# Out projection over the whole count build with ScalarE evacuation, and transposes placed inside matrix products

**Trace summary.** How to read it: one execution, slowest core, us unless ns; L and a number is a source line. 1 busy time by engine, 2 the same in 40 slices (tenths; PEclk the granted TensorE clock), 3 DMA queues, 4 the chain that set the end, 5 groups by cost and what they waited for, 6 DMA issues and landing times.

```text
span 2199.0 us, 41128 instructions
## 1 busy us (share of the span) xinstructions
PE 2066.2 (94%) x16448; PEld 1422.3 (65%) x16448; DVE 1243.1 (57%) x2250; ACT 723.2 (33%) x1080; POOL 1007.1 (46%) x783
## 2 busy tenths in 40 slices
PE   7989999999999999979989999999999998967997
PEld 6555564564459877734545577748877887865665
DVE  6784555547577899956534622446555633374332
ACT  5243444435454454420130513312212220052332
POOL 3218777878774300035503962049334322333554
PEclk9999999999999999979999999999999999987999
DMA  4302333323156410150001021211111212476886
GB/s 160 89 20 56 88 93 76 88 71 103 23 165 137 131 53 21 54 160 20 20 0 51 25 75 37 88 39 54 46 41 41 65 20 63 149 305 174 153 154 106
DMA packets 128119, 182.14 MB, mean 83 GB/s; under 512 B 52065, under 2 KB 97256, under 8 KB 121678
## 3 DMA queue, kind: packets, MB, share of 16 engines
q1 hardware_dynamic: 111102, 150.87, 22.7%
q0 software_dynamic: 16848, 28.90, 7.9%
HBM read 120.82 MB, written 53.49 MB: 79 GB/s over the span
## 4 chain that ended last, share of the span: by engine, by line
PE 84%; DVE 7%; issue 3%; POOL 2%; ACT 2%; DMA 1%; DVEq 0%; SPq 0%; POOLq 0%; ACTq 0%
PE ps L494 20%; PE ps L497 20%; PE ps L496 20%; PE pt L717 4%; PE ps L699 3%; DVE RB L798 3%; PE pt L912 2%; PE pt L479 1%; PE pt L1155 1%; PE ps L1175 1%; PE ps L1174 1%; PE ps L1176 1%; PE ps L1206 1%; PE ps L1205 1%; PE ps L1204 1%
## 5 line engine op out<-in xcount | busy, mean ns | idle before, releaser
L494 PE MATMUL ps<-WR,RB 128*128 128x256 f16 (+2 forms) x2248 | 629.5, 280 | 6.4 <-DVE SR L1817 2.9
L497 PE MATMUL ps<-WR,RB 128*128 128x256 f16 (+2 forms) x2248 | 629.1, 280 | 0.0
L496 PE MATMUL ps<-WR,RB 128*128 128x256 f16 (+2 forms) x2248 | 628.9, 280 | 0.0
L1532 POOL DMA_INDIRECT edges_sorted<-SR x160 | 199.8, 1249 | 120.0 <-DVE SR L1922 57.4
L494 PE MATMUL ps<-RB,WR 128*128 128x512 f16 (+1 forms) x720 | 246.7, 343 | 8.0 <-DVE RB L446 7.4
L494 PEld LDWEIGHTS ps<-WR,RB 128*128 128x128 f16 x2248 | 219.9, 98 | 51.5 <-DVE RB L446 3.1
L497 PEld LDWEIGHTS ps<-WR,RB 128*128 128x128 f16 x2248 | 219.7, 98 | 42.2 <-issue 0.8
L496 PE MATMUL ps<-RB,WR 128*128 128x512 f16 (+1 forms) x720 | 246.5, 342 | 0.0
L497 PE MATMUL ps<-RB,WR 128*128 128x512 f16 (+1 forms) x720 | 246.3, 342 | 0.0
L496 PEld LDWEIGHTS ps<-WR,RB 128*128 128x128 f16 x2248 | 220.2, 98 | 39.6 <-issue 0.8
L1473 POOL TENSOR_TENSOR WR<-WR,units 128x3072 f32<-128x3072 f32 (+2 forms) x16 | 74.2, 4636 | 371.6 <-PE ps L494 317.5
(11 more groups left out here) (348 smaller groups left out, 4052.5 us busy)
## 6 DMA issues: line engine op xcount, KB each, us to landing
WR<-in_w_moe SPq DMA_DIRECT2D x64, 256.0 KB, 3.7
moe_split<-WR SPq DMA_DIRECT2D x128, 128.0 KB, 1.8
RB<-moe_split SPq DMA_DIRECT2D x8, 2048.0 KB, 15.2
WR<-in_w_mix SPq DMA_DIRECT2D x12, 1024.0 KB
WR<-in_w_mix SPq DMA_DIRECT2D x8, 1536.0 KB
RB<-in_x SPq DMA_DIRECT2D x18, 512.0 KB, 6.4
WR<-in_w_out SPq DMA_DIRECT2D x8, 1024.0 KB
RB<-counts SPq DMA_DIRECT2D x10, 640.0 KB, 4.9
```

Source lines behind the costliest of these rows:

```text
L494: m = nc.tensor.matmul(o, ah, bh, start=(k == 0), stop=False)
L496: nc.tensor.matmul(o, ah, bl, start=False, stop=False)
L497: m = nc.tensor.matmul(o, al, bh, start=False, stop=(k == n - 1))
L1532: g.indirect_dma_start(edges_d, bass.IndirectOffsetOnAxis(pos[:, t:t + 1], 0), rec[:, t, :], None).then_inc(e_moved, 16)
```

**Timings so far.**

| what | value |
|---|---|
| profiled execution, its own time | 2200.82 us |
| span of its trace | 2199.0 us |
| busy, share of the span: TensorE (PE) | 2066.2 us (94%) |
| busy: VectorE (DVE) | 1243.1 us (57%) |
| busy: ScalarE (ACT) | 723.2 us (33%) |
| busy: GpSimd (POOL) | 1007.1 us (46%) |
| chain that ended last | PE 84%, DVE 7%, issue 3%, POOL 2%, ACT 2%, DMA 1% |

**Reference program.**

```python
edge_index = jnp.stack([src, dst])
xn = _layernorm(x, axis=-1)
x = x + _L0_gnn_ref(xn, ...) + _L0_mix_ref(xn[None], ...)[0]   # mix ends: normed @ W_out + b_out
x = x + _L0_ffn_ref(_layernorm(x, axis=-1)[None], ...)[0]      # silu(gate) * up, then down
xn = _layernorm(x, axis=-1)
x = x + _L1_gnn_ref(xn, ...) + _L1_mix_ref(xn[None], ...)[0]   # gnn: rms norm with ln_weight, W_root, W_rel
# _L0_gnn_ref: h = x @ W.T + b;  out = segment_sum(norm[:, None] * h[col], row)
# _L1_gnn_ref: out = norm_x @ W_root + bias + per-relation means of norm_x @ W_rel
```

**Change tried.** The out projection's units now come node tile by node tile after the first four tiles, at a spacing of 3.25 steps; the last four run behind the build. ScalarE copies a unit's result out, and GpSimd adds the residual rows, reloaded into freed weight buffers, in the gather stage. The four weight quarters each have a buffer of their own. The gathered rows `G0` are loaded tile by tile as their tile's units end, in place of one load. Transposes of the norm before the feed-forward are issued in the middle of a gather or `ffn_up` product instead of behind it, and VectorE makes two low halves ahead of the feed-forward product. `down` waits for its own part of the hidden rows. The root weight's gain, scale and high half go from GpSimd to ScalarE, and the two relation weights lose their scaling pass, because the gain is scaled once.

```diff
-OUTS_AT = [5 * u // 2 + 1 for u in range(4 * NT)]
+OUTS_AT = [1 + 13 * u // 4 for u in range(4 * NT - 4)]
+OUTS = [(i, c) for c in range(4) for i in range(4)] + [(i, c) for i in range(4, NT) for c in range(4)]
...
# TensorE
                 if st in OUTS_AT:
-                    u = OUTS_AT.index(st)
-                    if u >= 2:
-                        pe.wait_ge(evac, T0 + u - 1)
-                    unit(pe, SLOT0["mix0_out"] + u // NT, u, out_bank(u), OT0h, OT0l, u % NT)
+                    out_unit(pe, OUTS_AT.index(st))
+            for u in range(4 * NT - 4, 4 * NT):
+                out_unit(pe, u)
...
+                for k in range(NT):                       # gather(i, c, beside)
+                    if T == T0:
+                        pe.wait_ge(rows_loaded[k], 32)
+                    if k == 4 and beside is not None:
+                        turn1(beside)
...
+                x, m = woven(ps[:, t % 4, 0:w], terms, 2, lambda: turn1(beside)) if beside else three(
+                    ps[:, t % 4, 0:w], terms)
...
             for u in range(9):
                 for h in range(2):
-                    ffn_up(u, h)
-                    if u < 3:
-                        turn1(4 + 2 * u + h)
-            pe.wait_ge(h_done, 9)
+                    ffn_up(u, h, 4 + 2 * u + h if u < 3 else None)
...
             def down(i):
                 n = SLOT0["ffn_down"]
+                pe.wait_ge(h_done, 7 + i // 4)
...
# ScalarE
+            def out_copy(u):
+                i, c = OUTS[u]
+                act.wait_ge(mm_done, TILE0["mix0_out"] + u + 1)
+                nc.scalar.activation(X[:, i, c * 256:c * 256 + 256], out_bank(u), ACT.Copy,
+                                     scale=1.0 / (OS0 * WS)).then_inc(evac, 1)
...
+                if st in OUTS_AT:
+                    out_copy(OUTS_AT.index(st))
+                if st == 6:
+                    quarter_high(act, 2)
+                if st == 14:
+                    quarter_high(act, 3)
+            for u in range(4 * NT - 4, 4 * NT):
+                out_copy(u)
...
+                if i < 4:                                 # in the loop over the norm before the root product
+                    act.wait_ge(w_loaded, 16 * 25)
+                    for k in (2 * i, 2 * i + 1):
+                        m = nc.scalar.activation(root_w[:, k], root_w[:, k], ACT.Copy, scale=lnw[:, k:k + 1])
+                    ach.link(m)
+                if i == 4:
+                    act.wait_ge(slot_begun, 24)
+                    nc.scalar.activation(wh[0][:, 0:KD * FF], wst[:, 0:KD * FF], ACT.Copy).then_inc(w_high, 1)
...
# GpSimd
                 if width == KD * FF:
                     split_gain(width)
-                if scale != 1.0:
+                elif scale != 1.0:
                     split_scale(width)
...
                 g.tensor_tensor(ATl[i % 2], t32, ATh[i % 2], ALU.subtract).then_inc(at_lo, 1)
+                pool.wait_ge(evac, TILE0["agg0"])
+                pool.wait_ge(x_back[i % 2], 16 * (i // 2) + 16)
+                r = rows_of(i)
+                x = X[0:r, i].rearrange("p (b n) -> p b n", b=2)
+                ch.link(g.tensor_tensor(x, x, xres[i % 2][0:r], ALU.add))
...
-                if i == 0:
-                    split_begin(24, KD * FF, WS)
-                if i == 1:
-                    split_gain(KD * FF)
-                if i == 3:
-                    split_scale(KD * FF)
-                if i == 5:
-                    split_high(0, KD * FF)
                 if i == 7:
+                    pool.wait_ge(w_high, 19)
                     split_low(0, KD * FF)
...
# the DMA queue
-            sp.wait_ge(mm_done, TILE0["agg0"])
...
-            sp.dma_start(G0, g0_d).then_inc(g_back, 16)
+            for i in range(NT):
+                sp.wait_ge(mm_done, TILE0["mix0_out"] + OUTS.index((i, 3)) + 1)
+                sp.dma_start(G0[:, :, i], g0_d[:, :, i]).then_inc(rows_loaded[i], 16)
...
# VectorE
-                if st in OUTS_AT:
-                    u = OUTS_AT.index(st)
-                    if u < NT:
-                        dve.wait_ge(xr_loaded[u], 32)
-                    dve.wait_ge(mm_done, TILE0["mix0_out"] + u + 1)
-                    x = X[:, u % NT, u // NT * 256:u // NT * 256 + 256]
-                    stt(x, out_bank(u), 1.0 / (OS0 * WS), x, ALU.mult, ALU.add).then_inc(evac, 1)
                 add_rows(st)
-                if st - 3 in (OUTS_AT[0], OUTS_AT[NT], OUTS_AT[2 * NT]):
-                    weights_low(dve, 17 + OUTS_AT.index(st - 3) // NT)
+                if st == 9:
+                    quarter_low(dve, 2)
+                if st == 17:
+                    quarter_low(dve, 3)
...
                 if u < 3:
                     low1(4 + 2 * u)
+                    low1(5 + 2 * u)
...
-                if u < 3:
-                    low1(5 + 2 * u)
```

More of the change, by code:

```diff
@@ L146, in build_program @@
         XTh, XTl = R0(0, F16, KD, NP), R0(20480, F16, KD, NP)
-        OT0h, OT0l = R2(0, F16, KD, NP), R2(20480, F16, KD, NP)
+        OT0h, OT0l = R2(0, F16, NT, KD, TN), R2(20480, F16, NT, KD, TN)
         X = R1(0, F32, NT, DIM, parts=TN)
@@ L153, in build_program @@
         wl = [WR(12288 + 12288 * s + 6144, F16, 3072) for s in range(2)]
+        tails = WR(12288, F16, 2, 2, 3072)[:, :, :, 2048:3072]
+        xres = [tails[:, s].bitcast(F32) for s in range(2)]
         z = [SR(5120 * s, F32, NP, parts=TN) for s in range(2)]
@@ L316, in build_program @@
         z_normed, z_gained = sem("z_normed"), sem("z_gained")
-        gb_loaded, g_hi, g_back = sem("gb_loaded"), sem("g_hi"), sem("g_back")
+        gb_loaded, g_hi = sem("gb_loaded"), sem("g_hi")
         g_saved = [sem(f"g_saved{r}") for r in range(4)]
@@ L337, in build_program @@
         b_loaded = sem("b_loaded")
-        xr_loaded = [sem(f"xr_loaded{i}") for i in range(NT)]
+        x_back = [sem("x_back0"), sem("x_back1")]
+        rows_loaded = [sem(f"rows_loaded{i}") for i in range(NT)]
         x_biased = sem("x_biased")
@@ L515, in gemm_nodes, with g_unit @@
                     m.then_inc(mm_done, 1)
-        def unit(pe, n, t, o, xh, xl, i):
+        def g_unit(pe, u):
+            T, n, at = TILE0["gnn0"] + u, SLOT0["gnn0"] + u // NT, slice(u % NT * TN, (u % NT + 1) * TN)
+            wait_ring(pe, T)
             pe.wait_ge(w_split, n + 1)
             Wh, Wl = (w[n % 2][:, 0:2048].rearrange("p (k n) -> p k n", k=KD) for w in (wh, wl))
-            at = slice(i * TN, (i + 1) * TN)
-            x, m = three(o, [(xh[:, k, at], xl[:, k, at], Wh[:, k], Wl[:, k]) for k in range(KD)])
-            if t % NT == 0:
+            x, m = three(ps[0:TN, T % 4, 0:256], [(XTh[:, k, at], XTl[:, k, at], Wh[:, k], Wl[:, k])
+                                                  for k in range(KD)])
+            if u % NT == 0:
@@ L524, in unit, with quarter @@
                 x.then_inc(slot_begun, 1)
             m.then_inc(mm_done, 1)
[L527 to L530, removed]
+        def quarter(c):
+            if c == 0:
+                return tails[:, 0], tails[:, 1]
+            if c == 3:
+                return (wst_h.rearrange("p (b n) -> p b n", b=2) for wst_h in (WR(8192, F16, 2048), WR(0, F16, 2048)))
+            return (w[c - 1][:, 0:2048].rearrange("p (b n) -> p b n", b=2) for w in (wh, wl))
@@ new lines, in quarter_high, with quarter_low @@
+        def quarter_high(act, c):
+            act.wait_ge(w_loaded, 16 * (SLOT0["mix0_out"] + c) + 16)
+            if c == 1:
+                act.wait_ge(slot_begun, SLOT0["mix0_out"])
+            if c >= 2:
+                act.wait_ge(mm_done, TILE0["mix0_out"])
+            hi, _ = quarter(c)
+            nc.scalar.activation(hi, wst[:, 0:2048].rearrange("p (b n) -> p b n", b=2), ACT.Copy,
+                                 scale=WS).then_inc(w_high, 1)
+        def quarter_low(dve, c):
+            dve.wait_ge(w_high, SLOT0["mix0_out"] + c - 1)
+            hi, lo = quarter(c)
+            nc.vector.scalar_tensor_tensor(lo, wst[:, 0:2048].rearrange("p (b n) -> p b n", b=2), WS, hi, ALU.mult,
+                                           ALU.subtract).then_inc(w_split, 1)
@@ new lines, in out_unit @@
+        def out_unit(pe, u):
+            i, c = OUTS[u]
+            if i == 0:
+                pe.wait_ge(w_split, SLOT0["mix0_out"] + c + 1)
+            if u >= 2:
+                pe.wait_ge(evac, TILE0["mix0_out"] + u - 1)
+            Wh, Wl = (w.rearrange("p b (k n) -> p b k n", k=4) for w in quarter(c))
+            x, m = three(out_bank(u), [(OT0h[:, i, k], OT0l[:, i, k], Wh[:, k // 4, k % 4], Wl[:, k // 4, k % 4])
+                                       for k in range(KD)])
+            if i == 0:
+                x.then_inc(slot_begun, 1)
+            m.then_inc(mm_done, 1)
@@ L932, in turn, with woven, part_of, gather @@
                     t.then_inc(turn_done, 1)
-            def gather(i, c):
+            def woven(o, terms, at, middle):
+                first, _ = part_of(o, terms[:at], True, False)
```

(108 more changed lines are left out.)

**Effect.** Change in run time: -0.91%.

The changed kernel takes 2180.51 us (median of four runs, 2175.35 to 2181.55) where the kernel before takes 2199.69 us: ratio 0.9909, 95% interval 0.9897 to 0.9921, so 19 us or 0.9% faster. The profiled executions have spans of 2178.4 and 2199.0 us, 20.6 us apart.

The account below looks back on a forecast made before the run. TensorE and VectorE were held full through most of the build, VectorE staying the limit at about 1.40 us a step. Gains of 10 (build, hand-over), 7 (transposes), 3 (down) and 4 (root weight) sum to 24 us: 2175 us, range 2161 to 2190.

Parts of the forecast that it names:

- the build and its hand-over: Count build up to the gather: evacuations off VectorE, less new work and late units, plus held clock; net gain 10 us.
- the feed-forward with the wait before the down product: Gather and feed-forward products: transposes inside products gain 7 us, waiting per tile before the down product 3 us.
- the root weight: Before the root product: moving some 12 us of weight work off busy GpSimd, while TensorE lacks 2.9 us, gains 4 us.
- the wait before the down product: Feed-forward: having the down product wait per tile gains 3 us.
- both limits: Count build: TensorE busy all 20 us and VectorE 18.3 at 900 to 920 us; VectorE alone paces after about 922 us.
- 98 steps gain 0.17 each, some 16 us: Count build: without 418 ns evacuations VectorE's step falls from 1.57 to about 1.40 us, for 98 of 118 steps.
- 4 for new work: Count build: the new quarter split ahead of it and ScalarE's waiting for units eat 4 us of the gain.
- the way to no gain: Build: ScalarE stuck behind units keeps steps at 1.57 us; late units and GpSimd adds delay the gather; later gains lost; 2203 us.
- the four late units: Behind the build: units of about 2.6 us each push the gather's first transposes back by some 5 us.
- a clock that holds: Build and hand-over: TensorE, idle less, keeps its granted clock, worth 3 us.

**Why the prediction came out as it did.**

The forecast was 2175 us, 24 us faster; 2180.5 was measured, 19 us faster. The direction and the total were right, but the terms were not, and the total came so near because their errors partly cancelled: the build and its hand-over were taken for 10 us and gave 3.3, the feed-forward with the wait before the down product was taken for 10 and gave 14.9, the root weight was taken for 4 and its stretch became 2.3 shorter.

**The main cause is the feed-forward.** With the transposes set inside the products, VectorE's low halves first and the down product waiting tile by tile, put alone into the kernel before, the stretch from the first norm transpose to the first addition behind the down product fell from 121.6 to 106.7 us, as in the whole change, and the kernel went from 2199.2 to 2189.7 us, half of the whole gain. Between the traces of these two kernels it is 11.3 us; of the rest of the 14.9, 1.7 us went to a clock that fell in the root product. Neither of the first two does it alone: with VectorE's order undone the changed kernel took 2192.4 us and TensorE waited 8.6 us for low halves, with the transposes put back behind the products it took 2189.3 and waited 7.4 us.

**The feed-forward's 10 us were mis-sized, by the clock.** The step "2.5 us of idle time in each of three 20 us stretches, together with clocks down to 0.88; I take 7 us", with 3 us more for the wait before the down product, counted little more than the waits. The waits in the kernel before are 7.4 us for low halves and 2.3 us for the hidden rows. The clock granted in those three stretches of 20 us was 0.91, 0.95 and 0.88, which leaves 0.26 x 20 = 5.2 us of full-speed time ungranted; after the change it is 1.00 throughout. 7.4 + 2.3 + 5.2 = 14.9 us, of which 0.3 us of wait stays: an estimate of 14.6, against 14.9 measured. The two levels are 2.4 and 1.2 GHz, so the rows mean that TensorE ran at the lower level for some ten of those 60 us, behind waits of about 2.5 us each. The Trainium skill (TensorE: Matmul & The Clock Gate, What's actually happening) describes these two levels and that idleness brings the lower one; this trace agrees: the matmuls of 512 columns start 0.43 us apart for some 3 us behind the wait that ends at 1138.0 us in the kernel before, and 0.22 us apart after that.

**The build: both limits were named, and the gain was too large.** The prediction held TensorE and VectorE both to be full, and that was so: in the kernel before 5 steps and 2 units take TensorE 7.94 us, 1.59 us a step, and VectorE made 51 steps in 80 us, 1.57 each, with its evacuations and weight splits. The runs show that neither relief does much alone: with ScalarE evacuating but the units at the old spacing the build took 177.2 us, with the units spread but VectorE evacuating 175.1, with both 170.0, and in the kernel before 179.5. Part of the way from 179.5 may be neither: the kernel before makes three weight splits of 2.3 us on VectorE within the build, the other three kernels make one of them ahead of it, and no run separates that. Together they bring the step down to VectorE's own 1.43 us (14 steps in 20 us). The forecast put it at 1.40, near enough; what failed is "98 steps gain 0.17 each, some 16 us", from which it took 4 for new work. 0.17 us is the evacuations' busy time, 418 ns each, spread over the steps. But in the kernel before every second evacuation lay between two additions, where VectorE would have waited 0.20 us for the first anyway; it cost 0.03 us there and 0.33 elsewhere. Put back on VectorE in the changed kernel, 36 evacuations made the build 5.1 us longer, not 15. What the forecast named as the way to no gain, ScalarE held up by the units so that a step stays at 1.57 us, did not come: VectorE waited 1.1 us for ScalarE's copies in 140. The build became 9.5 us shorter, and its start came 2.8 us later: ScalarE makes the second weight quarter's high half (1.90 us) ahead of clearing the count matrix, which VectorE waits for, and the stage before ended 1.0 us later in that trace (the five other runs with the changed kernel's start began the build at 775.3 to 778.7 us, against 775.9). At the end of the build 6.7 us were left of the 12 that were forecast.

**The hand-over: the loss was seen, the gain from the clock was not there.** The prediction charged 5 us for the four late units and credited 3 for a clock that holds. The way to the first gather product became 3.8 us longer (10.4 to 14.1). With all 40 units inside the build it was 10.3 us again, so the late units are the cause. The clock did hold at the end of the build, 1.00 where it had been 0.67, but there TensorE had been mostly waiting. As the gather begins it is at the lower level in both kernels: matmuls of 512 columns start 0.43 us apart for 4.2 us before and for 3.6 us after, and the stretch from there gained 0.4 us.

**The root weight: the wrong wait, nearly the right size.** Moving the weight work off GpSimd was forecast at 4 us, because GpSimd was busy for 19.2 of 20 us at 1260 to 1280 us while TensorE lacked 2.9. Those 2.9 us were not GpSimd's: they are one wait of TensorE for VectorE, and after the change it is 2.9 us still, as TensorE's fifth root product needs a PSUM bank that VectorE empties only behind the last norm tile's low half. What went are two waits for the normalised rows (2.2 us), which GpSimd's list had held up, and a gap of 0.9 us. Beside the kernel before the stretch is 2.3 us shorter; but behind the wait that stays the clock is 0.91 after the change where it was 1.00, some 1.8 us by the row. Beside the kernel with the feed-forward part alone, which has the same 0.91 there, the stretch is 4.0 shorter (142.6 to 138.6 us).

What stays open: the down product's own wait was not run alone. With the transposes put back behind the products, the three waits of 7.4 us are the old ones and the stretch is 5.4 us shorter than in the kernel before; 2.0 us of that are the waits for the hidden rows and 3.4 us a clock that fell less. Either of the other two parts undone costs 9.5 or 10.5 us of the stretch, and these do not add. Why the clock falls behind one wait and not behind another of the same length is not shown.

**What to carry to other kernels.**

- When two engines are both full, price a relief of each against the other's pace: here either alone left 175 to 177 us of a build of 179.5, and both together made 170.0. The Trainium skill (Perfetto Trace Analysis, Optimization Strategy) advises interleaving regimes whose most-contended engine differs, and this case agrees, as the units now run through the stretch that VectorE alone had paced (at 920 to 940 us TensorE is busy for 19.3 us of 20 where it was for 16.2); but work pushed past the end of such a stretch has to keep out of the next chain's links.
- A TensorE wait costs what the row of waits says and, where the clock falls behind it, more: here 7.4 us of waits came with 5.2 us of clock in one kernel and with 1.8 in another. Take both from the windows, read whom a wait is for before pricing it (the 2.9 us beside a full GpSimd were VectorE's), and place what an engine's next product needs ahead of that engine's own follow-up work, on every engine in the chain.
- An instruction's busy time is not its price: one that falls into a wait of its own engine is nearly free.

**What the runs showed of the hardware that was not expected.**

Two additions of VectorE in a row, the second waiting for the first's semaphore, start 0.68 us apart for 0.48 us of work; an independent instruction of 0.42 us between them makes it 0.73 us.

The same waits do not always bring the same clock. In the kernel before three waits of about 2.5 us lie in stretches with granted clocks of 0.91, 0.95 and 0.88; with the transposes put back into the changed kernel there are the same 7.4 us of waits, and the clocks are 0.91, 1.00 and 1.00. The wait of 2.9 us in the root product is in every trace; the clock of the 20 us around it is 1.00 in the kernel before and 0.91 in the change. So two traces that differ by 1 to 2 us in such a stage need not differ in the work.
